# Expert routing batch by batch in the unit loop of latent attention, with row tiles gathered through a table

**Profile.** How to read it: one execution, slowest core, us unless ns; L and a number is a source line. 1 busy time by engine, 2 the same in 40 slices (tenths; PEclk the granted TensorE clock), 3 DMA queues, 4 the chain that set the end, 5 groups by cost and what they waited for, 6 DMA issues and landing times. The chain is left out here.

```text
span 1833.1 us, 24681 instructions
## 1 busy us (share of the span) xinstructions
PE 1538.4 (84%) x8650; PEld 918.1 (50%) x8650; DVE 1143.9 (62%) x2128; ACT 834.6 (46%) x1447; POOL 262.4 (14%) x233
## 2 busy tenths in 40 slices
PE   3777874999999999999999998957999996249991
PEld 2444533454446454464454643345666665227670
DVE  4455465778775787757967578757888885301115
ACT  1454542454553445534455354414767762113332
POOL 3200000211121211212112111110000000432220
PEclk9889987999999999999999999977999997569995
DMA  3100002000000001000000000024000004322214
GB/s 118 46 1 1 1 1 61 1 13 13 30 13 6 13 13 34 14 6 7 13 13 13 6 13 7 17 94 88 1 2 1 1 1 158 118 76 65 64 59 148
DMA packets 63256, 61.75 MB, mean 34 GB/s; under 512 B 20544, under 2 KB 54336, under 8 KB 62880
## 3 DMA queue, kind: packets, MB, share of 16 engines
q1 hardware_dynamic: 59728, 50.83, 9.6%
q0 software_dynamic: 3408, 9.34, 1.4%
HBM read 41.21 MB, written 18.81 MB: 33 GB/s over the span
## 5 line engine op out<-in xcount | busy, mean ns | idle before, releaser
L1073 DVE TENSOR_SCALAR xa_ex<-xa_ex 128x1024 f32<-128x1024 f32 x256 | 183.2, 716 | 179.0 <-ACT xa_ex L960 177.6
L960 ACT ACTIVATE xa_ex<-xa_p_s 128x1024 f32<-128x1024 f32 x256 | 261.1, 1023 | 45.9 <-PE xa_p_s L818 45.7
L818 PE MATMUL xa_p_s<-xa_qT,xa_kT 64*128 64x512 f32 x1024 | 256.3, 617 | 10.2 <-ACT xa_kT L915 5.7
L829 PE MATMUL xa_p_o<-xa_ex,xa_kv 128*64 128x512 f32 x1024 | 250.7, 608 | 13.1 <-DVE xa_ex L1073 13.1
L1082 DVE TENSOR_TENSOR xa_acc<-xa_acc,xa_ex 128x1024 f32<-128x1024 f32 x192 | 256.2, 1334 | 6.6
L908 ACT ACTIVATE xa_kv<-xa_p_bg 128x512 f32<-128x512 f32 x128 | 77.1, 602 | 231.5 <-PE xa_p_bg L768 231.5
L757 POOL TENSOR_TENSOR xa_kv<-xa_t 128x256 f32<-128x256 f32 x64 | 67.3, 1051 | 724.3 <-DVE xa_t L989 724.3
L829 PEld LDWEIGHTS xa_p_o<-xa_ex,xa_kv 128*64 128x64 f32 x1024 | 61.4, 136 | 186.1 <-issue 149.0
L818 PEld LDWEIGHTS xa_p_s<-xa_qT,xa_kT 64*128 64x128 f32 x1024 | 87.2, 186 | 118.0 <-issue 61.1
L1460 ACT ACTIVATE la_prob<-la_p_s,la_nmx 128x512 f32<-128x512 f32 (+3 forms) x256 | 118.3, 536 | 34.9 <-DVE la_nmx L1557 33.8
L768 PE MATMUL xa_p_bg<-xw_wkv_hi,xa_cT_hi 128*128 128x256 f32 x512 | 113.4, 303 | 8.1 <-ACT xa_cT L902 4.5
(11 more groups left out here) (290 smaller groups left out, 2576.6 us busy)
## 6 DMA issues: line engine op xcount, KB each, us to landing
xa_rcp<-xa_inverse_rows SPq DMA_DIRECT2D x62, 128.0 KB, 2.9
rows<-la_blank SPq DMA_DIRECT2D x39, 129.0 KB, 5.5
me_xt<-rows SPq DMA_DIRECT2D x39, 129.0 KB, 2.1
xw_cx<-in_ctx SPq DMA_DIRECT2D x4, 1024.0 KB, 5.5
me_w1s<-in_L_ffn_w SPq DMA_DIRECT2D x8, 512.0 KB, 10.6
me_w2s<-in_L_ffn_w SPq DMA_DIRECT2D x8, 512.0 KB, 10.2
me_w1s<-routed SPq DMA_DIRECT2D x8, 512.0 KB, 7.5
xw_cx<-in_L_xattn_Wkv SPq DMA_DIRECT2D x4, 512.0 KB, 5.5
```

The costliest lines, as they stand in the source:

```text
L818: last = nc.tensor.matmul(p_s[:, u % 2, j, :], kT[rows, p % 2, c * P:(c + 1) * P], qT[rows, p % 2, :], start=True, stop=True)
L829: last = nc.tensor.matmul(p_o[j * XD:(j + 1) * XD, :], kv[:, p % 2, c, P + j * XD:P + (j + 1) * XD], ex[:, u % 4, j, :], start=(c == 0), s ...
L960: nc.scalar.activation(ex[:, u % 4, :, :], p_s[:, u % 2, :, :], ACT.Exp, scale=XD ** -0.5).then_inc(m["exp_ready"], 1)
L1073: nc.vector.tensor_scalar(e, e, LO, HI, ALU.max, ALU.min).then_inc(m["clipped"], 1)
```

**Timings so far.**

| | us |
|---|---|
| median of 3 runs | 1839.09 (1837.59 to 1842.31) |
| profiled execution, its time | 1834.9 |
| profiled execution, its span | 1833.1 |
| last operation of latent attention to first product of the tile loop | about 1535 to 1628.7 |
| tile loop (39 tiles) | about 1627 to 1790 |
| from the loop to the end | about 1790 to 1833 |

**Computes.**

```python
def _moe(h, gate_w, w1, w2):                      # 8 experts, top 2, hidden 512
    t = h.reshape(B * S, D)
    top_v, top_i = jax.lax.top_k(t @ gate_w, TOP_K)
    gates = jax.nn.softmax(top_v, axis=-1)
    combine = jnp.zeros((T, N_EXP), t.dtype).at[jnp.arange(T)[:, None], top_i].add(gates)
    hid = jax.nn.silu(jnp.einsum('td,edh->teh', t, w1))
    ye = jnp.einsum('teh,ehd->ted', hid, w2)
    return jnp.einsum('te,ted->td', combine, ye).reshape(B, S, D)
x = x + _mla(_rmsnorm(x, g1), Wq, Wdkv, Wuk, Wuv, Wo)  # 16 heads, causal
x = x + _moe(_rmsnorm(x, g2), gate_w, w1, w2)
```

**Patch.** Routing moves out of the expert stage. For batches 0 to 2 it is done in the unit loop, while the following batch's units run: VectorE takes statistics at unit 13, the inverse root at 14 and 15, the rows at 15, the pick at 19, the gates at 21 and the rows' places at 23; TensorE gets the transposes, the logits and the ranks as fills at 17, 19 and 22. Batch 3 does the same after the last unit, in a tail of 26 steps where there were 18. GpSimd writes each batch's eight tiles of rows as soon as their places are known. Since the sizes of the groups are not yet known, each expert has a region of 2,048 rows, so 129 tiles of blank rows are stored where there were 39. After batch 3 a table says which rows each of the 39 tiles reads, and GpSimd gathers them by it; before, SyncE read them in order. The expert stage now begins with the weights, with one semaphore for each expert, and loads x2 after them. pT shrinks by a quarter, which changes only where its columns lie.

```diff
-        TAIL = 18
+        TAIL = 26
+        STATS, ROOT, ROWS, PICK, GATES, SLOTS = 13, 14, 15, 19, 21, 23
+        route = {17: [("TT", k) for k in range(KD)], 19: [("LG", 0)], 22: [("RK", 0)]}
...
+            if b >= 1:
+                out += [(b - 1, f) for f in route.get(w, [])]
+            if b > B:
+                out += [(b - 1, f) for f in route.get(w + UB, [])]
...
-            for i in range(SLOT_TILES):
+            for i in range(NE * NT + 1):
                 sp.dma_start(rows_dram[i * P:(i + 1) * P, :], blank[:, :]).then_inc(m["rows_blank"], 16)
-            sp.wait_ge(m["rows_blank"], 16 * SLOT_TILES)
+            sp.wait_ge(m["rows_blank"], 16 * (NE * NT + 1))
...
+            pool.wait_ge(m["rows_blank"], 16 * (NE * NT + 1))
+            for b in range(B):
+                pool.wait_ge(m["copied"], UP + b + 1)
+                pool.wait_ge(m["slots_ready"], UP + b + 1)
+                for i in range(TB):
+                    for j in range(2):
+                        pool.indirect_dma_start(rows_dram[:, :], bass.IndirectOffsetOnAxis(ap=slot_i[:, b, j, i:i + 1], axis=0),
+                                                xe[:, j, i, :], None).then_inc(m["scattered"], 16)
+            pool.wait_ge(m["scattered"], 16 * 2 * NT)
...
+                elif f[0] == "TT":
+                    pe.wait_ge(m["rows_ready"], UP + b + 1)
+                    srcs = [xe[:, 0, i, f[1] * P:(f[1] + 1) * P] for i in range(TB)]
+                elif f[0] == "LG":
+                    out_of((b, ("TT", KD - 1)))
+                    for i in range(TB):
+                        for k in range(KD):
+                            last = nc.tensor.matmul(out[:, i * NE:(i + 1) * NE], tT[:, k, i * P:(i + 1) * P], gate[:, k, :], start=(k == 0), stop=(k == KD - 1))
+                elif f[0] == "RK":
+                    pe.wait_ge(m["chosen"], UP + b + 1)
+                    rows = chosen[:, :, :].rearrange("p t e -> p (t e)")
+                    nc.tensor.matmul(out[:, 0:TB * NE], ones[:, :], rows, start=True, stop=True)
+                    last = nc.tensor.matmul(out[:, TB * NE:2 * TB * NE], before[:, :], rows, start=True, stop=True)
...
+            def second_rows(b):
+                act.wait_ge(m["scaled"], UP + b + 1)
+                act.wait_ge(m["scattered"], 16 * 2 * TB * b)
+                for i in range(TB):
+                    t = b * TB + i
+                    last = nc.scalar.activation(xe[:, 1, i, 0:D], X[:, t, :], ACT.Copy, scale=rstd[:, t:t + 1])
+                last.then_inc(m["copied"], 1)
+            def exp_difference(b):
+                act.wait_ge(m["diff_ready"], UP + b + 1)
+                nc.scalar.activation(gt[:, 2, :], gt[:, 1, :], ACT.Exp).then_inc(m["ediff_ready"], 1)
...
+            def route_stats(b):
+                dve.wait_ge(m["free_dve"], UP + ring.dve[ring.no[b, ("Y", 1)] + 1])
+                row_stats(nc, ch, [X[:, b * TB + i, :] for i in range(TB)], st, mv, tmp)
+                ch.step(nc.vector.tensor_tensor(tmp[:, 0:TB], mv[:, 0:TB, 0], mv[:, 0:TB, 0], ALU.mult))
+                ch.step(nc.vector.scalar_tensor_tensor(mv[:, 0:TB, 1], mv[:, 0:TB, 1], 1e-6, tmp[:, 0:TB], ALU.add, ALU.add))
+            def route_root(b, steps, start):
+                r = rstd[:, b * TB:(b + 1) * TB]
+                if start:
+                    rsqrt_guess(nc, ch, r, mv[:, 0:TB, 1], tmp[:, 0:TB])
+                rsqrt_newton(nc, ch, r, mv[:, 0:TB, 1], tmp[:, 0:TB], steps)
+                if not start:
+                    nc.vector.memset(tmp[:, 0:1], 0.0).then_inc(m["scaled"], 1)
+            def route_rows(b):
+                dve.wait_ge(m["scattered"], 16 * 2 * TB * b)
+                if b == 0:
+                    dve.wait_ge(m["iota_ready"], UP + 7)
+                nc.vector.tensor_copy(xe[:, :, :, D], dests[:, :, b * TB:(b + 1) * TB])
+                for i in range(TB):
+                    t = b * TB + i
+                    last = nc.vector.tensor_scalar(xe[:, 0, i, 0:D], X[:, t, :], rstd[:, t:t + 1], None, ALU.mult)
+                last.then_inc(m["rows_ready"], 1)
+            def route_pick(b):
+                for i in range(TB):
+                    last = nc.vector.max(mx[:, i, :], lg[:, i, :])
+                ch.step(last)
+                for i in range(TB):
+                    last = nc.vector.max_index(ix[:, i, :], mx[:, i, :], lg[:, i, :])
+                dve.wait_ge(m["ediff_ready"], UP + b)
+                nc.vector.tensor_tensor(gt[:, 1, :], mx[:, :, 1], mx[:, :, 0], ALU.subtract).then_inc(m["diff_ready"], 1)
+                ch.step(last)
+                ch.step(nc.vector.tensor_copy(top[:, :, :], ix[:, :, 0:2]))
+                for j in range(2):
+                    last = nc.vector.tensor_tensor(oh[:, j, :, :], num[:, :].unsqueeze(1).broadcast_to([P, TB, NE]),
+                                                   top[:, :, j:j + 1].broadcast_to([P, TB, NE]), ALU.is_equal)
+                ch.step(last)
+                nc.vector.tensor_tensor(chosen[:, :, :], oh[:, 0, :, :], oh[:, 1, :, :], ALU.add).then_inc(m["chosen"], 1)
+            def route_gates(b):
+                dve.wait_ge(m["ediff_ready"], UP + b + 1)
+                ch.step(nc.vector.tensor_scalar_add(gt[:, 0, :], gt[:, 2, :], 1.0))
+                ch.step(nc.vector.reciprocal(gt[:, 0, :], gt[:, 0, :]))
+                nc.vector.tensor_copy(xe[:, 0, :, D + 1], gt[:, 0, :])
+                ch.step(nc.vector.tensor_tensor(xe[:, 1, :, D + 1], gt[:, 2, :], gt[:, 0, :], ALU.mult))
+            def route_slots(b):
+                for i in range(TB):
+                    t = b * TB + i
+                    nc.vector.tensor_tensor(place[:, i, :], rk[:, 1, i, :], run[:, t, :], ALU.add)
+                    ch.step(nc.vector.tensor_tensor(run[:, t + 1, :], run[:, t, :], rk[:, 0, i, :], ALU.add))
+                ch.step(nc.vector.tensor_tensor(place[:, :, :], place[:, :, :], base[:, :].unsqueeze(1).broadcast_to([P, TB, NE]), ALU.add))
+                for j in range(2):
+                    last = nc.vector.tensor_tensor(oh[:, j, :, :], oh[:, j, :, :], place[:, :, :], ALU.mult)
+                ch.step(last)
+                ch.step(nc.vector.tensor_reduce(slot[:, :, :], oh[:, :, :, :], AX.X, ALU.add))
+                nc.vector.tensor_copy(slot_i[:, b, :, :], slot[:, :, :]).then_inc(m["slots_ready"], 1)
+            def tile_tables():
+                nc.vector.tensor_tensor(lower[:, :, :], num[:, :].unsqueeze(2).broadcast_to([P, NE, NE]),
+                                        num[:, :].unsqueeze(1).broadcast_to([P, NE, NE]), ALU.is_gt)
+                ch.step(nc.vector.tensor_scalar(size_i[:, :], run[:, NT, :], float(P - 1), None, ALU.add))
+                ch.step(nc.vector.tensor_scalar(size_i[:, :], size_i[:, :], P.bit_length() - 1, None, ALU.arith_shift_right))
+                ch.step(nc.vector.tensor_scalar(size[:, :], size_i[:, :], 1.0, float(P), ALU.max, ALU.mult))
+                ch.step(nc.vector.tensor_tensor(spread[:, :, :], lower[:, :, :], size[:, :].unsqueeze(1).broadcast_to([P, NE, NE]), ALU.mult))
+                ch.step(nc.vector.tensor_reduce(first_row[:, :], spread[:, :, :], AX.X, ALU.add))
+                ch.step(nc.vector.tensor_tensor(reached[:, :, :], starts[:, :].unsqueeze(2).broadcast_to([P, N, NE]),
+                                                first_row[:, :].unsqueeze(1).broadcast_to([P, N, NE]), ALU.is_ge))
+                ch.step(nc.vector.tensor_reduce(expert[:, :], reached[:, :, :], AX.X, ALU.add))
+                ch.step(nc.vector.tensor_tensor(reached[:, :, :], reached[:, :, :], first_row[:, :].unsqueeze(1).broadcast_to([P, N, NE]), ALU.mult))
+                ch.step(nc.vector.tensor_reduce(begin[:, :], reached[:, :, :], AX.X, ALU.max))
+                ch.step(nc.vector.tensor_scalar(expert[:, :], expert[:, :], 1.0, None, ALU.subtract))
+                nc.vector.tensor_copy(expert_i[:, :], expert[:, :])
+                ch.step(nc.vector.scalar_tensor_tensor(begin[:, :], expert[:, :], float(CAP), begin[:, :], ALU.mult, ALU.subtract))
+                ch.step(nc.vector.tensor_tensor(begin[:, :], begin[:, :], starts[:, :], ALU.add))
+                ch.step(nc.vector.tensor_scalar(begin[:, :], begin[:, :], float(NE * CAP), spare[:, 0:1], ALU.min, ALU.add))
+                nc.vector.tensor_copy(place_i[:, :], begin[:, :])
...
+                for rb in range(B):
+                    at = g - (rb + 1) * UB
+                    if at == STATS:
+                        route_stats(rb)
+                    if at == ROOT:
+                        route_root(rb, 2, True)
+                    if at == ROWS:
+                        route_root(rb, 2, False)
+                        route_rows(rb)
+                    if at == PICK:
+                        route_pick(rb)
+                    if at == GATES:
+                        route_gates(rb)
+                    if at == SLOTS:
+                        route_slots(rb)
```

(165 more changed lines are left out.)

102 lines of the change are left out of this document (44 added, 58 removed).

**After the run.** Change in run time: +0.57%.

| | before | after |
|---|---|---|
| median, us | 1839.82 (11 runs, 1834.23 to 1842.31) | 1849.75 (11 runs, 1843.98 to 1854.90) |
| ratio to before | 1 | 1.0057 (95% interval 1.0043 to 1.0071) |
| span of the profiled execution | 1833.1 | 1847.5 |
| first to last row maximum of batches 1 to 3 | 201.2 | 247.5 |
| last residual of latent attention to the end | 297.0 | 267.6 |

The changed kernel is slower by 0.57%, about 10 us; between the two profiled executions it is 14.4 us. The fourth line is from the end of the first row maximum of batch 1 to the end of the last one of batch 3, which is the unit loop in which batches 0 to 2 are routed; it is called the stretch from here on. The two last lines make up nearly all of the 14.4: 46.2 lost, 29.4 won, and 1.0 and 1.5 us won ahead of the stretch and between its end and the last residual.

A forecast was written before the change was run, and what follows sets the result against it. The prediction took TensorE to bound the unit and tile loops, with TensorE waiting between them; 1839 - 28 us gained between the loops + 21 us of routing added in the unit loop = 1832 us, range 1812 to 1851.

The forecast's parts named there:

- 28 us won between the loops: Between unit loop and tile loop: 71 us instead of 96 to VectorE's first tile, first two products done meanwhile; 28 us gained.
- 21 us lost in the unit loop: Unit loop: routing of three batches added, about 7 us a batch after VectorE's idle time, 21 us in all.
- a tail of 33 us: After the last unit: batch 3's statistics, root, rows, transposes, logits, pick, ranks, places and eight writes in series, 33 us.
- a wait of about 31 us for weights and x2: Start of expert stage: 10.5 MB of weights no longer load under routing, 29 us at 367 GB/s, about 31 from stage start.
- an add of 5: Before VectorE's first tile: VectorE adds x2, which now comes last, 4 x 1.23 us, counted as 5.
- two products done meanwhile: Before VectorE's first tile: the first two products are done meanwhile, counted within the 28 us gain.
- The tile loop stayed TensorE's: Tile loop: TensorE, 160.3 of 163 us busy, still bounds; GpSimd's gather and write take two 1.3 us issues against 4.1 a tile.
- The blank stores cost nothing in the loop: Stores of blank rows: they grow to 17 MB but lie off the path.
- 12 us of VectorE a batch: Unit loop: each of three batches' routing adds about 12 us of VectorE work in short chains.
- 5 or 6 of VectorE's idle time: Unit loop: about 0.6 us idle per 3.5 us unit, 5 or 6 us over ten units, leaving about 7 a batch.
- TensorE's 5 us a batch: Unit loop: each of three batches' routing adds about 5 us of TensorE work.
- The forecast's way to a slower kernel: Unit loop: VectorE's lumps find no slack, TensorE's fills add, 15 us a batch, 1856 us; slower by over 0.3%: chance 0.26.

**Why the prediction was wrong.**

The forecast was 1832 us, from 28 us won between the loops and 21 us lost in the unit loop; measured were 1849.75 us. That lies just inside the range of 1812 to 1851, but the direction was wrong: 10 us slower instead of 7 faster. Below, the unit loop's time is that from the end of the first row maximum of batch 1 to the end of the last one of batch 3, in one profiled execution of each kernel.

- **The gain between the loops was right, in part by luck.** Forecast: 71 us from the last residual of latent attention to VectorE's first tile, instead of 96, as a tail of 33 us, a wait of about 31 us for weights and x2, and an add of 5. Measured: 71.8 instead of 100.3, with a tail of 33.8, 33.6 from the first issue to x2's landing, and an add of 4.4. The time before was thus read 4 us short, and the 3 us that the sum added for two products done meanwhile made up for most of that. To the end of the kernel 29.4 us were won, against 28 forecast. (The terms listed for the tail add up to 32 us, not 33.)
- **The tile loop stayed TensorE's, as forecast.** From VectorE's first tile to the first sum at the end it took 162.8 us, with TensorE busy 154.7 of them, before 163.7, although GpSimd gathers the rows as well as writing the results.
- **The blank stores cost nothing in the loop, as forecast.** With the routing of batches 0 to 2 left out and all else of the change kept, the unit loop took 201.14 us, in the kernel before 201.22, and the whole kernel ran at 0.9826 of the time before.
- **The step that failed is the cost in the unit loop: 21 us forecast, 46.2 measured.** It was worked out as 12 us of VectorE a batch, less 5 or 6 of VectorE's idle time, so 7 us a batch. TensorE's 5 us a batch were put at nothing, without a reason, and its clock was no term of the sum. The runs showed in its place:
  - VectorE's operations. Put in the loop alone, with TensorE's clock kept at 1.00 by zero-weight matmuls in its gaps, they lengthened it by at most 15.7 us, 5.2 a batch. VectorE was busy 25.2 us longer, 8.4 a batch and not 12, and at least 9.5 us of that found idle time, 3.2 a batch, where 5 or 6 were forecast. So this term was forecast too high, not too low. (The forecast also reckoned with units of 3.5 us; 71 units took 201.2 us, 2.8 each.)
  - TensorE's added matmuls. With these alone the loop was 18.0 us longer, 6.0 a batch, in a profiled execution that was the slowest of its run (14.7 us by the medians of the totals). They take 11.2 us by themselves, on an engine that was busy 192.6 of 201.1 us, and its idle time did not shrink (8.6 before, 9.7 with them). Nor did they overlap VectorE's delays: the two parts alone cost 26.9 and 18.0 us, and 46.3 together.
  - TensorE's clock. VectorE's operations delay the row maxima, TensorE idles, and its granted clock falls to the lower of its levels, 1.2 GHz. With VectorE's part alone the clock over the loop was 0.93 and TensorE was busy 16.2 us longer with the same instructions; with zero-weight matmuls in its gaps the clock was 1.00 and the loop 11.2 us shorter, though these took 14.0 us.

The main cause of the outcome is thus that the routing was moved from a place where the engines waited anyway into a loop that TensorE already filled to 96%: 46.2 us were paid there for 29.4 won. In the changed kernel TensorE's busy time in the loop rose by 33.8 of the 46.2 us and its idle time by 12.4, at a mean clock of 0.90 instead of 1.00. The added matmuls explain 11.2 of the 33.8, so some 22 us, the largest share, are matmuls at the lower clock. This split is an estimate from the busy times. The runs show that at least 11 us of it can be undone: filling TensorE's gaps shortened the loop by 11.2 us with VectorE's part alone and by 11.0 in the changed kernel, where the total fell by 4 or 5 us only (1849.75 to 1846.13, 0.28% by the ratios).

The forecast's way to a slower kernel, in which VectorE's lumps find no slack and TensorE's matmuls add to them, put 15 us on a batch and came to 1856 us, outside the forecast's own range. The 15 us is what was measured a batch (46.2 for three); the reason is in part another, since VectorE did find some slack and the clock took its place.

The Trainium skill, on its page "TensorE: Matmul & The Clock Gate", section "HAM oscillation — how this bites in real kernels", tells of a kernel whose waits for transfers are longer than the bursts of matmuls between them: each such wait sends TensorE back to the slow clock, and the cost is paid again each time. The trace agrees in kind: in the changed kernel the eight transposes of one unit took 1.97 us where the clock was low and 1.09 elsewhere. The waits differ: here they were short ones in a loop that was otherwise busy, none over 1.7 us.

**What to carry to other kernels.**

Work that is moved into the shadow of another stage is free only where that stage's engines have idle time. Here it went to an engine that was 96% busy, and its 11.2 us there were paid in full, beside what another engine's delays cost and not under them. Where TensorE sets the pace, a chain on another engine that makes it wait in several short gaps can cost the gaps and then the slow clock behind them, so add to the waits what its matmuls cost at the lower level; whether that is the case can be tried by filling the gaps with matmuls that change nothing. And read what a stage's other loads hide before taking away the work that covered them: here 10.5 MB of loads came out from under the routing and took 33.6 us of the 92 that the routing and its writes had taken before.

**What the runs showed of the hardware.**

TensorE's granted clock fell without any long pause. With VectorE's part of the routing alone in the loop the longest single gap was 1.7 us, and three gaps of 0.78, 1.32 and 1.09 us within 8 us went ahead of one fall. Matmuls whose weights are all zero, put into the gaps, were enough to keep the clock at 1.00 in that kernel. In the whole changed kernel they raised it from 0.90 to 0.95; there it fell, for instance, right behind 16 logits matmuls that took 1.95 us, with no gap over 0.39 us in the 8 us before.

The slow stretches also came where no routing had yet been done, and the same gaps did not always bring one. Early in batch 1 TensorE has gaps of 0.3, 0.8 and 0.6 us in every kernel without the zero-weight matmuls. Behind them the changed kernel and the one with TensorE's added matmuls alone lost 3.1 us at the lower clock; the kernel before, the one without routing in the loop and the one with VectorE's part alone, whose TensorE had executed the same instructions up to there, lost nothing. With these gaps filled the changed kernel lost nothing there either. What decides between them was not tried.

Logits are dear on TensorE for their size: 48 records of 8 columns took 5.9 us with TensorE's added matmuls alone in the loop, 0.12 us each, while 24 records of transposes with 128 columns took 3.2 us, 0.13 us each.
